# GpSimd multiplies silu by the spread scores for the leftover tiles of a mixture of experts

## The edit

For the ten leftover tiles GpSimd multiplies silu by the spread scores in place, as soon as silu is there, in a new function `weigh`, called at the head of each step of GpSimd's loop, ahead of the additions of that step. VectorE then waits for that and makes one product, of the weighed silu and up, where it made two.

```diff
--- before.py
+++ after.py
@@ -347,7 +347,7 @@
         down_psum, scaled_ready, acc_ready, out_done = map(sem, ("down_psum", "scaled_ready", "acc_ready", "out_done"))
         ctx_hi_ready, ctx_low_psum, ctx_lo_ready = map(sem, ("ctx_hi_ready", "ctx_low_psum", "ctx_lo_ready"))
         minus_ready = sem("minus_ready")
-        mix_ready = sem("mix_ready")
+        mix_ready, weighed = sem("mix_ready"), sem("weighed")
         late_low_ready = sem("late_low_ready")
         score_ready, scoreT_psum, scoreT_ready, score_stored = map(
             sem, ("score_ready", "scoreT_psum", "scoreT_ready", "score_stored"))
@@ -567,7 +567,16 @@
                 nc.gpsimd.tensor_tensor(out=dn_lo[:, own], in0=dn_w[:, own], in1=dn_hi[:, own].bitcast(F32), op=ALU.subtract)\
                     .then_inc(late_low_ready, 1)
 
+            def weigh(v):
+
+                m = tile_of(v)[2]
+                pool.wait_ge(silu_ready, v + 1)
+                pool.wait_ge(mix_score_in[m], 16 * len(mix_pieces(m)) * (v // V_HALF + 1))
+                nc.gpsimd.tensor_tensor(out=silu[:, v % 2, :], in0=silu[:, v % 2, :], in1=score_mix[:, m], op=ALU.mult).then_inc(weighed, 1)
+
             for v in range(V_TOTAL + 1):
+                if v in MIX_TILES:
+                    weigh(v)
                 if v in LATE_LOWS:
                     pool.wait_ge(act_ready, v)
                     late_lows(LATE_LOWS.index(v))
@@ -1014,18 +1023,14 @@
                 nc.vector.tensor_tensor(out=score[:].rearrange("p e n -> p n e"), in0=prob[:], in1=rank[:], op=ALU.mult).then_inc(score_ready, 1)
 
             def product(v):
-                dve.wait_ge(silu_ready, v + 1)
+                if v in MIX_TILES:
+                    dve.wait_ge(weighed, MIX_TILES.index(v) + 1)
+                else:
+                    dve.wait_ge(silu_ready, v + 1)
                 if v >= 2:
                     dve.wait_ge(act_hi_ready, v - 1)
                     dve.wait_ge(*low_made(v - 2))
-                product = nc.vector.tensor_tensor(out=act[:, v % 2, :], in0=silu[:, v % 2, :], in1=bank[2 + v % 2][:], op=ALU.mult)
-                if tile_of(v)[1] == MIX:
-                    link(product)
-                    m = tile_of(v)[2]
-                    dve.wait_ge(mix_score_in[m], 16 * len(mix_pieces(m)) * (v // V_HALF + 1))
-                    product = nc.vector.tensor_tensor(out=act[:, v % 2, :], in0=act[:, v % 2, :],
-                                                      in1=score_mix[:, m], op=ALU.mult)
-                product.then_inc(act_ready, 1)
+                nc.vector.tensor_tensor(out=act[:, v % 2, :], in0=silu[:, v % 2, :], in1=bank[2 + v % 2][:], op=ALU.mult).then_inc(act_ready, 1)
 
             def low_part(v):
                 dve.wait_ge(act_ready, v + 1)
```

## The computation

```python
# attention part: x = x + tanh(g) * (context rows gathered along a DTW path)
# expert part, on the layer-normed x, 1024 tokens of width 128:
probs = softmax(h @ router_w.T)                # 8 experts
scores = where(rank < sampled_k, probs, 0)
for e in range(8):
    g = h @ gate_w[e].T                        # inner width 336
    u = h @ up_w[e].T
    y = (silu(g) * u) @ down_w[e].T
    out = out + scores[..., e:e+1] * y
x = x + tanh(g_ffn) * out
```

## Where the time went without the edit

| | us |
|---|---|
| time, median of 3 | 245.48 (244.69 to 246.26) |
| the profiled execution's own time | 246.74 |
| its span | 244.8 |
| PE busy in the span | 197.5 (81%) |
| DVE busy in the span | 200.0 (82%) |
| ACT busy in the span | 124.4 (51%) |
| POOL busy in the span | 33.9 (14%) |

### Profiler output for the unedited kernel

One profiled execution on the slowest core, in us unless ns is written; L12 is line 12 of the kernel. 1 busy time (PEld: TensorE's weight loads), 2 busy tenths in 40 slices (PEclk: granted clock), 3 DMA queues, 4 the chain that ended last, 5 costly groups with the idle time before them and its releaser, 6 DMA issues.

```text
span 244.8 us, 3321 instructions
## 1 busy us (share of the span) xinstructions
PE 197.5 (81%) x846; PEld 139.6 (57%) x846; DVE 200.0 (82%) x883; ACT 124.4 (51%) x227; POOL 33.9 (14%) x27
## 2 busy tenths in 40 slices
PE   7960465668678788955399999999998999999995
PEld 2550333445446357522147567677785778878884
DVE  2881678999999998897885796989689998999973
ACT  2250044465965735691057197965354664555640
POOL 8000000000000000005800010004444220222400
PEclk9996579995999999995979999999999999999999
DMA  6036659921112112000000000004357041411201
GB/s 220 0 101 140 91 174 375 365 84 46 54 44 64 42 59 68 18 0 0 4 0 0 0 0 0 1 29 152 129 175 214 15 114 47 129 43 43 84 2 46
DMA packets 13836, 19.39 MB, mean 79 GB/s; under 512 B 1714, under 2 KB 9458, under 8 KB 13562
## 3 DMA queue, kind: packets, MB, share of 16 engines
q1 hardware_dynamic: 13498, 18.52, 25.0%
q10 hardware_dynamic: 320, 0.67, 0.8%
HBM read 15.28 MB, written 3.83 MB: 78 GB/s over the span
## 4 chain that ended last, share of the span: by engine, by line
DVE 43%; PE 39%; issue 6%; DMA 4%; ACT 4%; SPq 2%; ACTq 0%; DVEq 0%; POOL 0%; POOLq 0%
DVE ring L832 10%; PE bank L1242 8%; PE bank L1244 8%; PE bank L1243 8%; DVE mring L827 7%; DVE mring L825 7%; PE bank L1113 4%; DMA Dk<-dist_dram 4%; DVE act L1021 3%; DVE act_lo L1035 3%; DVE lab L874 2%; DVE junk L886 2%; SPq L469 2%; DVE DT L807 2%; PE bank L1225 2%
## 5 line engine op out<-in xcount | busy, mean ns | idle before, releaser
L1151 PE MATMUL bank<-ring,c 128*128 128x256 f32 (+2 forms) x80 | 27.0, 423 | 30.6 <-DVE ring L832 30.6
L707 ACT ACTIVATE silu<-bank 128x512 f32<-128x512 f32 x42 | 25.0, 598 | 31.4 <-PE bank L1244 31.3
L832 DVE TENSOR_TENSOR_SCAN ring<-mring,Dk 128x33 f32<-128x33 f32 x142 | 32.2, 227 | 8.2 <-DMA Dk<-dist_dram 8.0
L605 ACT ACTIVATE K<-bank,c 128x256 f16<-128x256 f32 (+2 forms) x40 | 17.6, 509 | 41.0 <-PE bank L1152 41.0
L1151 PEld LDWEIGHTS bank<-ring,c 128*128 128x128 f32 x80 | 14.7, 208 | 40.7 <-DVE ring L832 27.3
L1021 DVE TENSOR_TENSOR act<-silu,bank 128x512 f32<-128x512 f32 x42 | 28.7, 685 | 10.4 <-ACT silu L707 8.1
L1242 PE MATMUL bank<-xT_hi,gu_hi 128*128 128x512 f32 x82 | 34.0, 415 | 1.4 <-DVE act L1026 0.8
L1035 DVE TENSOR_TENSOR act_lo<-act,act_hi 128x512 fp32r<-128x512 f32 x42 | 33.1, 790 | 0.2 <-ACT act_hi L713 0.2
L1243 PE MATMUL bank<-xT_lo,gu_hi 128*128 128x512 f32 x82 | 32.5, 396 | 0.0
L1244 PE MATMUL bank<-xT_hi,gu_lo 128*128 128x512 f32 x82 | 32.3, 394 | 0.0
L825 DVE TENSOR_TENSOR mring<-ring 128x32 f32<-128x32 f32 x142 | 27.5, 193 | 5.9
(11 more groups left out here) (184 smaller groups left out, 347.4 us busy)
## 6 DMA issues: line engine op xcount, KB each, us to landing
score_wide<-score_dram SPq DMA_DIRECT2D x16, 256.0 KB, 3.2
gu_w<-w_gu SPq DMA_DIRECT2D x1, 2688.0 KB, 11.6
sign_dram<-K SPq DMA_DIRECT2D x16, 128.0 KB, 1.7
dn_w<-w_down SPq DMA_DIRECT2D x1, 1344.0 KB, 15.2
score_mix<-score_dram SPq DMA_DIRECT2D x8, 160.0 KB, 3.3
dist_dram<-DT SPq DMA_DIRECT2D x4, 256.0 KB, 2.4
Dk<-dist_dram SPq DMA_DIRECT2D x8, 128.0 KB
masks<-sign_dram SPq DMA_DIRECT2D x15, 64.0 KB
```

Of the source, the lines that this page charges most:

```text
L707: nc.scalar.activation(silu[:, v % 2, :], bank[v % 2][:], ACT.Silu).then_inc(silu_ready, 1)
L832: nc.vector.tensor_tensor_scan(out=ring[:, u, :], data0=mring[:, u, :], data1=Dk[:, :, t], initial=FAR, op0=ALU.min, op1=ALU.add)\
L1151: mm(dst, ident, left, start=True, stop=False)
```

## Expected

The prediction took TensorE to set the pace almost everywhere, with 1.22 us of first-half stalls to gain; about half of that, 0.5 us, came off and nothing in the second half, giving 245.0 us, range 243.7 to 247.3.

## On the chip

The edit cost 1.2% of the run time.

The change makes the kernel slower: 248.16 us (median of 4 runs, 246.75 to 249.75) against 245.38 us (median of 4), a ratio of 1.0117 with a 95% interval of 1.0063 to 1.017. Run once more against fresh runs of the kernel before (last experiment), the ratio was 1.0094 (1.0048 to 1.0139). Ratios and intervals leave out an execution that took over 1.5% longer than the fastest of its kernel.

A forecast was written before the change was run, and what follows sets the result against it.

The forecast's parts named there:

- That TensorE sets the pace and a shorter VectorE queue can give little: Where the change acts, TensorE is busy almost throughout; its first-half stalls, 1.22 us, are the most to be gained.
- The longer chain: At each leftover tile, GpSimd's multiplication between silu and product plus one more hand-over adds an estimated 0.75 us.
- Sharing, VectorE's side: Low parts meeting new GpSimd work stretch by about 0.7 us, giving back most of what VectorE saves.
- Sharing, GpSimd's side: Ten new multiplications on GpSimd, each priced at 1.28 us, the time of an operation of the same shape.
- From 0.7 us later to 0.5 us earlier: First half, followed tile by tile: the range in which leftover tiles would finish compared with the kernel before.
- 0.5 us off in the first half: The first half's 1.22 us of TensorE stalls shrink by about half, so 0.5 us is taken off.
- Nothing lost in the second half: Second half: no change, since the longer chain fits in two tiles of TensorE work between product and bank reuse.
- The other side, 249.2 us: GpSimd, full in the first half, delays TensorE 0.75 us at each of five tiles, 3.75 us; slower by over 1%: 0.15.
- the sign of both halves: First half 0.5 us faster, second half unchanged; within 1% given 0.80, faster by over 1% 0.05.

The follow-up runs named there:

- last experiment: The whole change run once more, unaltered, against fresh runs of the kernel before: 247.36 us against 245.52, ratio 1.0094.

## Review

### Why the prediction was wrong

The main cause of the measured loss (248.16 us against 245.38, ratio 1.0117): round the leftover tiles, GpSimd's additions, GpSimd's new multiplications and VectorE's low parts can't run at once and go one after the other. (A low part is VectorE's subtraction of a product's high part from the product; it reads two operands from SBUF.) With an addition, a low part and a multiplication in every tile this makes 1.24 + 0.44 + 1.25 = 2.93 us a tile, and TensorE, which needs only 2.1, waits for what stands at the end of the row: the product, or the low part. Taking any of the three out ends the loss. Counted from the silu of tile 14 to that of tile 41 (the stretch, below), the kernel before takes 60.67 us and the changed one 62.38; with the low parts round the leftover tiles cut to one column it takes 59.20, with the additions cut 59.42, with the multiplications cut 58.85. Each cut also takes away collisions that the kernel before had, so these figures show that the row as a whole costs, and not the share of each.

- **That TensorE sets the pace and a shorter VectorE queue can give little: right in kind, too small in size.** The prediction capped the gain at 1.22 us, from two windows of TensorE's busy time. With only one column multiplied on GpSimd, the stretch fell by 1.82 us. The busy time of a stalled matmul hides part of the stall.
- **The longer chain: right.** The prediction put it at 0.75 us for each leftover tile. At tile 27, where nothing collides, the product ends 2.68 us after the start of silu in place of 2.04, 0.64 more.
- **Sharing, VectorE's side: right for one operation, wrong in sum.** The prediction said that low parts would be stretched by about 0.7 us beside GpSimd, and products with a PSUM operand would not. Low parts of 0.68 us took 1.16 and 1.48 us; products and scalings kept their 0.68. With a GpSimd multiplication merely put beside the kernel before, second products and low parts took up to 1.71 and 1.77 us and the kernel 252.16 us. But it also said that this would give back most of what VectorE saves, and it didn't: all low parts together grew by 1.7 us (33.1 to 34.8), and VectorE's busy time fell by 7.8 (200.0 to 192.2). VectorE came to wait for GpSimd instead. The Trainium skill, page SBUF — State Buffer, section SBUF: two separate sides, says that GpSimd and VectorE have one pair of SBUF ports in common, that an operation holds it for its whole length, and that a VectorE operation with two SBUF inputs needs it, against a GpSimd operation that reads SBUF. The traces agree: a low part of one column took 0.65 us beside an addition and 0.16 without one.
- **Sharing, GpSimd's side: the step that failed.** The prediction priced every new multiplication at 1.28 us. It used the stretching only against VectorE. Five of ten multiplications took 1.69 us or more, and the mean was 1510 ns. Ahead of four of them a low part that had waited for an addition went in; ahead of the fifth, tile 31's, a low part had started 0.15 us earlier. That sets the pace at 2.93 us a tile. With the low parts cut no multiplication took over 1.30 us, the pace was 2.51 us a tile, and the loss was gone.
- **"From 0.7 us later to 0.5 us earlier", and 0.5 us off in the first half: wrong.** Counted from tile 14, the products of the first half's leftover tiles end 0.1 to 0.9 us later than before, none earlier, and the first half loses 0.82 us. The kernel with GpSimd's multiplications in the first half alone took 1.0041 of the time before.
- **Nothing lost in the second half: wrong.** It loses 0.89 us, 0.40 at the pair of leftover tiles 30 and 31 and 0.43 at the pair 34 and 35. The chain with one undisturbed multiplication does fit, as tile 27 shows (no TensorE stall there, silu of 28 no later than before). What doesn't fit is a pair of leftover tiles with an addition near. At tile 31 the multiplication took 1.69 us, the addition behind it ran beside a low part, which took 1.17 us, and TensorE waited for that until 220.41. Tile 35's silu was ready at 225.47 us, but an addition stood ahead; its multiplication ran from 225.96 to 227.71, and TensorE stopped for the product until 228.48. The queue must be followed there too, though the tiles look sparse.
- **The other side, 249.2 us:** the prediction's strongest rival was that GpSimd, full in the first half, holds TensorE up by 0.75 us at each of five tiles, 3.75 us in all. GpSimd was full there (5.00 of 5.00 us in 185 to 190), but the half lost 0.82 us, about a quarter. The silus of tiles 15 to 17 came no later than before, and the kernel before had stalls of its own in the same place (0.97 us in 185 to 190), so that only the difference is lost. That the time came close to this rival's is in part luck, since half the loss lay in the second half and part of the first result ahead of both.
- **The size.** The stretch explains 1.7 us of the measured 2.8 (interval 1.5 to 4.2 us by the ratio); the same kernel run again measured 2.3 (1.2 to 3.4). Both intervals hold 1.7. In the first profile another 1.39 us arose before any leftover tile; they were absent in the second. The forecast of 245.0 us, with a top of 247.3, missed mainly by the sign of both halves.

### What to carry to other kernels

Before moving work from VectorE to GpSimd, write down GpSimd's operations and the VectorE operations that read two operands from SBUF, in order, as if they ran on one engine. Where that sum per tile exceeds the bottleneck's time per tile and the bottleneck waits for the end of the row, the kernel loses time, less what reserve there is and what it already lost there (here 2.93 against 2.1 us a tile, and 0.82 us lost in the first half). A VectorE operation that had to wait for GpSimd holds up GpSimd's next one, if that follows at once. And look for pairs: the single leftover tile of the second half fitted here, and both pairs of it, each with an addition near, lost 0.4 us.

### What the runs showed of the hardware

- Work on GpSimd that nobody on the bottleneck waits for can cost as much as work in the chain: ten multiplications of 1.29 us undisturbed (12.9 us in all), put beside the kernel before, which keeps VectorE's second products, added 6.04 us to the time from the silu of tile 14 to that of tile 41.
- The length of the waiting operation doesn't matter: with a GpSimd addition beside it a low part of one column took 0.65 us in place of 0.16, and one of 512 columns 1.16 in place of 0.68, about 0.5 us more in both.
- From the silu of tile 14 to that of tile 41, two executions of the changed program took 62.38 and 62.41 us, while the silu of tile 14 came between 174.08 and 177.02 us in eight profiles of kernels that are alike up to there. In the profiles with the latest two (176.28 and 177.02 us) the granted clock between 115 and 130 us was 0.56 and 0.53, against 0.85 in that of the kernel before; but 0.66 went with the earliest tile 14 (174.08 us), so the clock there isn't the whole account. A difference of 1% is better read from a stretch with a milestone at each end than from a span.
